# A two-layer cross-attention kernel on one core: unread matmuls are put into TensorE's program at four places

## The chip, the cores and the metric

One Trainium2 chip, one of its cores. The time is device time of one execution in microseconds (us); the kernel before was run three times on the chip, and one further execution was recorded by the hardware profiler. The engines are called as the profile calls them: PE is TensorE's matmuls and PEld its weight loads, DVE is VectorE, ACT is ScalarE, POOL is GpSimd, and SP is the engine that issues most of the transfers (DMAs).

## The reference

32 batches go through two layers. Layer 0 projects `x` and the context with one 128x128 matrix, makes a 512x512 energy matrix for each batch, takes a softmax over it, divides by the column sums, and adds a rectified projection to `x`. Layer 1 is grouped attention with 32 query heads and 8 key heads of 16 columns, an output projection, a residual and a layer norm. Cut to what matters:

```
energy = einsum('bnc,bcm->bnm', x_q, x_k);  attention = softmax(energy) / (1e-07 + column sums)
x      = x + relu(w_t @ (x - x_v @ attention) + b_t)
q, k, v = x @ Wq + bq, ctx @ Wk + bk, ctx @ Wv + bv
out    = softmax(q k^T * 0.25 + mask) v @ Wo + bo
result = layernorm(out + x) * gamma + beta
```

Everything is float32. A product is made of three matmuls on values split into a high and a low part, or of one float32 matmul, which the trace shows as two instructions.

## The kernel before, in words

The 32 batches are worked in 16 pairs. A pair passes through stages: 0 (projection z of the next pair's `x`), 1 (layer 0, keys and values), 2 (queries, scores, softmax, values) and 3 (output projection and layer norm). `iteration(i, ...)` overlaps stage 1 of pair i, stage 2 of pair i-1 and stage 3 of pair i-2. Ahead of the loop there are `first_iteration(-1, ...)`, `first_iteration(0, ...)` and iterations 1 and 2; iterations 3 to 14 are a loop; iteration 15 and `last_pairs` are written out again behind it. In `last_pairs` there is no new pair to overlap with: only stages 2 and 3 of the last pair and stage 3 of the one before.

The order on each engine is written out by hand, and each engine runs its list in order; semaphores tie the lists together. PSUM has eight banks, handed out in a ring: the tables `LAST_WIDE_USES` and so on list in order which product takes the next bank, and `wait_slot` makes an engine wait until the product that held the bank before has been read (the `RELEASE` table tells by whom).

The start. SP issues the loads of `x` for pair 0 (`xs`), `w_qk`, the context (`ys`), `Wk`, `Wv` and all masks (2 MB). PE's first matmul (L772) is the product of `w_qk` with itself; VectorE splits it into `gram_h` and `gram_l` (L1457, L1459) and then splits `xs` (L1464). When `xs` has been split, SP loads the next pair's `xs` (L371, issued from `next_x`). PE goes on with z_project (L783 to L785), two products of the weights (L1109, L1110), the transposes of the context (L830), the energies (L806 to L808), tva_project (L794 to L796), kv_project (L840 to L842) and attend (L821). GpSimd splits the next pair's `xs` (L545, L547) ahead of `add_bias` (L576) and `scale_values` (L583), which attend waits for. SP loads the next pair's `ys` and `Wq` (L374, L429) once `ys` has been split and its transposes are done. After v_transpose (L849) PE reads a flag and branches to a masked or an unmasked version of all that follows.

The end, `last_pairs`, in PE's order: residual_transpose of both halves (L871); q_project 0 and 1 (L861 to L863, 12 matmuls of 256 columns each), which wait for `x2l` of GpSimd (L644); max_scores 0 (L885, 32 rows); q_project 2 and 3; max_scores 1, 2 and 3, whose maxima VectorE takes (L1564) between the low parts of the queries (`ql`, L1557); out_project of the pair before, first half ("wo0" here, L939 to L941, 12 matmuls of 512 columns); max_spread (L900, waits for `mrow` of VectorE, L1579), from which VectorE copies `mrep` (L1585) and SP writes it into `qstack` (L404); out_project of the second half ("wo1"), which waits for `atl` of GpSimd (L649), which waits for `ath` of ScalarE (L1236), which waits for wo0's end; then scores (L914), whose exponentials ScalarE takes (L1220), values (L927), the same for the second half, and last_out_project 0 and 1 (L1075 to L1077), in four groups of three matmuls that each wait for a quarter of `atl` (L720). Behind the last of them VectorE adds the residual, takes the statistics, and works out the root; the output is then stored.

Of the kernel before, what the change touches and what calls it, by code (L numbers as in the profile page):

```python
# [36 lines left out]
P = 128  # L37
B = 32
PAIRS = B // 2
# [51 lines left out]
LAST_GEN_USES = (  # L91
)
LAST_WIDE_USES = (
# [6 lines left out]
)  # L100
GEN_SLOTS, WIDE_SLOTS = 0, 8

# [16 lines left out]
def build_xattn(nc, x, ctx, mask, w_qk, w_v, w_t, b_t, Wq, Wk, Wv, Wo, bo, gamma, beta, columns, consts, out):  # L119
    es = ExitStack()  # L120
    with es:
# [19 lines left out]
        gram_h = sb("gram_h", [P, P], F32R)  # L141
# [120 lines left out]
        wo_in = es.enter_context(nc.semaphore("wo_in"))  # L262
        rows_in = es.enter_context(nc.semaphore("rows_in"))
        allmask_in = es.enter_context(nc.semaphore("allmask_in"))
        one_ready = es.enter_context(nc.semaphore("one_ready"))
        gram_ps = es.enter_context(nc.semaphore("gram_ps"))
        gram_high = es.enter_context(nc.semaphore("gram_high"))
# [74 lines left out]
        def slot(plan, name):  # L342
            return plan[name][0]

        def wait_slot(eng, plan, name, i, have=None):

            _, prev, back = plan[name]
            if prev is not None:
                signal, n, stage = RELEASE[prev]
                if have is not None and have[0] == signal:  # L350
                    if (1 - back - stage) * SEMS[signal] + n <= have[1] * SEMS[signal] + have[2]:
                        return
                wait(eng, signal, i - back + 1 - stage, n)
# [178 lines left out]
        def _(pool):  # L532
            one_col = one.broadcast_to([P, N])
            nc.gpsimd.memset(one[:], 1.0).then_inc(one_ready, 1)
            nc.gpsimd.memset(v2[:], 1.0).then_inc(v2_ones, 1)
            pool.wait_ge(one_ready, 1)

# [229 lines left out]
        def _(pe):  # L767
            mm = nc.tensor.matmul


            pe.wait_ge(wqk_in, 16)
            mm(banks[:, GRAM_BANK, 0:P], wqk_s, wqk_s, start=True, stop=True).then_inc(gram_ps, 1)  # L772
            pe.wait_ge(cst_in, 16)
# [78 lines left out]
            def q_project(q, plan, i, g):  # L852
                name = f"q{g}"
                if g == 0:
                    wait(pe, "x2l_done", q, 1)
                    if isinstance(q, int) and q == 0:
                        pe.wait_ge(wq_ready, 1)
                wait_slot(pe, plan, name, i)
                o = banks[:, slot(plan, name), 0:2 * P]
                for k in range(KC):  # L860
                    mm(o, wq_h[:, k, g], x2h[:, k], start=k == 0, stop=False)  # L861
                    mm(o, wq_h[:, k, g], x2l[:, k], start=False, stop=False)  # L862
                    last = mm(o, wq_l[:, k, g], x2h[:, k], start=False, stop=k == KC - 1)  # L863
                last.then_inc(sem["q_ps"], 1)

            def residual_transpose(q, plan, i, j):
                name = f"r{j}"
                wait(pe, "x2_done", q, j)
                wait_slot(pe, plan, name, i)
                for k in range(KC):  # L870
                    last = nc.tensor.transpose(banks[:, slot(plan, name), bass.ts(k, P)], x2[:, k, j], ident)  # L871
                last.then_inc(sem["r_ps"], 1)
# [23 lines left out]
            def max_spread(q, plan, i):  # L896

                wait(pe, "mrow_done", q, 2)
                wait_slot(pe, plan, "m", i)
                mm(banks[:, slot(plan, "m"), 0:P], mrow[:].rearrange("x t o p j g -> x (t o p j g)"),  # L900
                   ident_r[:], start=True, stop=True).then_inc(sem["m_ps"], 1)
# [29 lines left out]
            def out_project(q, plan, i, j):  # L931
                name = f"wo{j}"
                if isinstance(q, int) and q == 0:
                    pe.wait_ge(wo_ready, 1)
                wait(pe, "atl_done", q, j)
                wait_slot(pe, plan, name, i, have=("atl_done", -2, j))
                o = banks[:, slot(plan, name)]
                for g in range(G):
                    mm(o, ath[:, g], wo_h[:, g], start=g == 0, stop=False)  # L939
                    mm(o, ath[:, g], wo_l[:, g], start=False, stop=False)  # L940
                    last = mm(o, atl[:, g], wo_h[:, g], start=False, stop=g == G - 1)  # L941
                last.then_inc(sem["wo_ps"], 1)
# [94 lines left out]
            def first_iteration(i, plan, s0, s1, s2, s3, masked):  # L1037
# [22 lines left out]
                if s1:  # L1060
# [5 lines left out]
                    attend(i, plan, 1, 1)  # L1066
                    v_transpose(i, plan)

            def last_out_project(j):
                name = f"wo{j}"  # L1070
                wait_slot(pe, END, name, PAIRS + 1)
                o = banks[:, slot(END, name)]
                for g in range(G):
                    pe.wait_ge(last_atl, 4 * j + g + 1)
                    mm(o, ath[:, g], wo_h[:, g], start=g == 0, stop=False)  # L1075
                    mm(o, ath[:, g], wo_l[:, g], start=False, stop=False)
                    last = mm(o, atl[:, g], wo_h[:, g], start=False, stop=g == G - 1)  # L1077
                last.then_inc(sem["wo_ps"], 1)

            def last_pairs(masked):  # L1080
                i, q, plan = PAIRS, PAIRS - 1, LAST
                residual_transpose(q, plan, i, 0)
                residual_transpose(q, plan, i, 1)
                q_project(q, plan, i, 0)
                q_project(q, plan, i, 1)
                max_scores(q, plan, i, 0, masked)
                q_project(q, plan, i, 2)
                q_project(q, plan, i, 3)
                max_scores(q, plan, i, 1, masked)
                max_scores(q, plan, i, 2, masked)  # L1090
                max_scores(q, plan, i, 3, masked)
                out_project(q - 1, plan, i, 0)
                max_spread(q, plan, i)
                out_project(q - 1, plan, i, 1)
                for kv in range(KV):
                    scores(q, plan, i, 0, kv, masked)
                values(q, plan, i, 0, 0)
                values(q, plan, i, 0, 1)
                for kv in range(KV):
                    scores(q, plan, i, 1, kv, masked)  # L1100
                values(q, plan, i, 1, 0)
                values(q, plan, i, 1, 1)
                last_out_project(0)
                last_out_project(1)

            first_iteration(-1, START, True, False, False, False, False)
# [760 lines left out]
```

## Time and profile before

| | us |
|---|---|
| three runs | 785.52, 786.86, 790.73 |
| median | 786.86 |
| span of the profiled execution, first to last instruction | 788.3 |

The page gives no other time of the profiled execution than its span, so the span stands for it; it is 1.44 us above the median of the runs and inside their range. Share of the span in which each engine was busy: PE 94%, PEld 77%, VectorE 76%, GpSimd 73%, ScalarE 61%. [...]

### The profile page before, as it was taken

To read this page: it belongs to the slowest core of one execution; us is meant where nothing else is said; L and a number is where in the kernel's file an instruction comes from. 1 tells how busy PE (TensorE), PEld (TensorE's weight loads), DVE (VectorE), ACT (ScalarE), POOL (GpSimd) and SP (SyncE) were. 2 spreads that over 40 slices of the span, in tenths; PEclk is the share of its full clock that TensorE was granted. 3 is DMA by queue.
4 is the path that set the end of the run, shared out by engine and by line. 5 is a ranking of instruction groups with operands and counts; after the bars stand their busy time and mean duration, and the time that the engine had idled before them with its cause. 6 is when DMAs were issued, how large, how long until landed. Compare 5 with 4: busy or idle time off the path is not lost.

```text
span 788.3 us, 17370 instructions
## 1 busy us (share of the span) xinstructions
PE 738.5 (94%) x5015; PEld 605.9 (77%) x5015; DVE 601.3 (76%) x1047; ACT 481.4 (61%) x1074; POOL 571.8 (73%) x754
## 2 busy tenths in 40 slices
PE   6798999989999999999999999999999999998773
PEld 5686877878788788878878788887878888785642
DVE  5874885958779696878969686887969687795747
ACT  5754749376574947657493866758485775748161
POOL 4885388676877968686896868688796868757054
PEclk9999999999999999999999999999999999999796
DMA  8333251523426152343516134352614334241511
GB/s 306 106 95 91 78 141 55 141 78 120 110 87 163 53 146 82 108 110 96 153 63 153 67 120 110 100 136 73 165 44 139 98 111 119 77 121 61 134 37 60
DMA packets 55755, 84.86 MB, mean 108 GB/s; under 512 B 9520, under 2 KB 29616, under 8 KB 55600
## 3 DMA queue, kind: packets, MB, share of 16 engines
q1 hardware_dynamic: 55008, 84.25, 37.1%
q10 hardware_dynamic: 720, 0.27, 0.2%
q8 instruction: 14, 0.23, 0.1%
q14 instruction: 13, 0.11, 0.0%
HBM read 24.72 MB, written 8.39 MB: 42 GB/s over the span
## 4 chain that ended last, share of the span: by engine, by line
PE 80%; DMA 8%; DVE 3%; issue 3%; POOL 2%; SPq 2%; ACT 1%; DVEq 0%; POOLq 0%; ACTq 0%
PE banks L821 9%; PE banks L914 8%; PE banks L927 7%; DMA qstack<-mrep 5%; PE banks L861 4%; PE banks L939 4%; PE banks L885 4%; PE banks L862 4%; PE banks L863 4%; PE banks L941 3%; PE banks L940 3%; PE banks L808 3%; PE banks L806 3%; PE banks L807 3%; PE banks L794 3%
## 5 line engine op out<-in xcount | busy, mean ns | idle before, releaser
L1564 DVE TENSOR_REDUCE maxima<-banks 128x4 f32<-128x512 f32 x256 | 160.0, 685 | 9.9 <-PE banks L885 8.0
L1220 ACT ACTIVATE prob<-banks 128x512 f32<-128x512 f32 x256 | 134.9, 609 | 37.5 <-PE banks L914 36.4
L576 POOL TENSOR_TENSOR ta<-ta,cb_s 128x516 f32<-128x516 f32 x64 | 77.0, 1203 | 96.5 <-ACT ta L1161 96.5
L1589 DVE RECIPROCAL dens<-dens 128x512 f32<-128x512 f32 x30 | 100.5, 3348 | 50.9 <-DMA dens<-sides 50.9
L821 PE MATMUL banks<-ta,att 128*128 128x130 f32 x1024 | 120.2, 275 | 0.4 <-POOL ta L583 0.4
L821 PEld LDWEIGHTS banks<-ta,att 128*128 128x128 f32 x1024 | 117.9, 190 | 2.5 <-POOL ta L583 0.6
L1153 ACT ACTIVATE att<-banks,negmax 128x512 f32<-128x512 f32 x128 | 88.6, 714 | 21.1 <-DVE negmax L1514 20.8
L1514 DVE TENSOR_REDUCE negmax<-banks 128x1 f32<-128x512 f32 x128 | 85.8, 687 | 12.1 <-PE banks L808 11.9
L1204 ACT ACTIVATE qh<-banks,bq_s 128x256 fp32r<-128x256 f32 x64 | 30.7, 480 | 99.5 <-PE banks L863 99.5
L914 PE MATMUL banks<-qstack,kstack 128*128 128x512 f32 x256 | 80.7, 420 | 10.0 <-DMA qstack<-mrep 9.8
L861 PE MATMUL banks<-x2h,wq_h 128*128 128x256 f32 x256 | 74.6, 292 | 4.1 <-POOL x2l L644 4.1
L1539 DVE SCALAR_TENSOR_TENSOR x<-ta 128x512 f32<-128x512 f32 x32 | 27.9, 871 | 59.3 <-PE banks L871 58.7
L862 PE MATMUL banks<-x2l,wq_h 128*128 128x256 f32 x256 | 72.7, 284 | 0.0
L863 PE MATMUL banks<-x2h,wq_l 128*128 128x256 f32 x256 | 72.7, 284 | 0.0
L649 POOL TENSOR_TENSOR atl<-at,ath 128x512 fp32r<-128x512 f32 x30 | 44.2, 1475 | 33.0 <-ACT ath L1236 33.0
L914 PEld LDWEIGHTS banks<-qstack,kstack 128*128 128x128 f32 x256 | 44.4, 191 | 30.3 <-issue 13.8
L927 PE MATMUL banks<-prob,v 128*32 128x512 f32 x512 | 62.0, 599 | 2.9 <-ACT prob L1220 2.9
L1161 ACT ACTIVATE ta<-banks 128x386 f32<-128x386 f32 x128 | 61.1, 503 | 1.7 <-PE banks L796 1.6
L1167 ACT ACTIVATE x2h<-banks 128x512 fp32r<-128x512 f32 x32 | 17.4, 595 | 60.9 <-PE banks L830 60.9
L861 PEld LDWEIGHTS banks<-x2h,wq_h 128*128 128x128 f32 x256 | 48.9, 191 | 6.5 <-POOL x2l L644 4.4
L939 PE MATMUL banks<-wo_h,ath 128*128 128x512 f32 x120 | 50.8, 423 | 2.9 <-POOL atl L649 2.0
L806 PE MATMUL banks<-zh,yh 128*128 128x512 f32 x128 | 52.8, 413 | 0.0
(177 smaller groups left out, 1997.7 us busy)
## 6 DMA issues: line engine op xcount, KB each, us to landing
qstack<-qh SPq DMA_DIRECT2D x128, 128.0 KB, 2.3
xs<-in_x SPq DMA_DIRECT2D x16, 512.0 KB, 3.6
ys<-in_ctx SPq DMA_DIRECT2D x16, 512.0 KB, 3.6
kstack<-kph SPq DMA_DIRECT2D x128, 64.0 KB, 2.0
qstack<-ql SPq DMA_DIRECT2D x64, 128.0 KB, 2.3
out_x<-late SPq DMA_DIRECT2D x32, 256.0 KB, 2.1
dens<-sides SPq DMA_DIRECT2D x62, 128.0 KB, 2.0
kstack<-kpl SPq DMA_DIRECT2D x64, 64.0 KB, 2.0
```

The source lines that it names most:

```text
L821: last = mm(o, att[:, j, n, bass.ts(m, P)], ta[:, j, n, 0:BW], start=n == 0, stop=n == KC - 1)
L861: mm(o, wq_h[:, k, g], x2h[:, k], start=k == 0, stop=False)
L862: mm(o, wq_h[:, k, g], x2l[:, k], start=False, stop=False)
L863: last = mm(o, wq_l[:, k, g], x2h[:, k], start=False, stop=k == KC - 1)
L914: last = mm(o, kstack[:, j, 2 * p + odd], qstack[:, p, j], start=True, stop=not masked)
L927: last = mm(banks[32 * p:32 * p + 32, slot(plan, name)], v2[:, j, 2 * p + odd], prob[:, 2 * p + odd], start=True, stop=True, tile_position ...
L939: mm(o, ath[:, g], wo_h[:, g], start=g == 0, stop=False)
L1153: nc.scalar.activation(att[:, j, n], banks[:, slot(plan, f"en{j}{n}")], exp_f, bias=negmax[:, j, n:n + 1], accum_out=rowsum[:, j, n:n + 1] ...
L1220: nc.scalar.activation(prob[:, 2 * p + odd], banks[:, slot(plan, f"st{j}{kv}")], exp_f).then_inc(sem["prob_done"], 1)
L1514: nc.vector.tensor_reduce(negmax[:, j, n:n + 1], banks[:, slot(plan, f"en{j}{n}")], AX.X, ALU.max, negate=True).then_inc(sem["negmax_done" ...
L1564: nc.vector.tensor_reduce(maxima[:, 0, :, p, :, g].rearrange("x o j -> x j o"), banks[:, slot(plan, f"mx{g}{p}")].rearrange("x (j o s) -> ...
L1589: nc.vector.reciprocal(dens[:], dens[:]).then_inc(sem["dinv_done"], 1)
```

## The change

GpSimd fills `dens` (128x512) with ones at its start, behind the fill of `one` and ahead of that of `v2`. PE waits for that and runs five float32 matmuls of 256 columns on it, ahead of its wait for `w_qk`. In `last_pairs` PE runs 15 matmuls of 512 columns (`gram_h` with `xh`) behind the residual transposes ("idle0"), 6 behind max_spread ("idle1") and 8 between last_out_project 0 and 1 ("idle2"). Nobody reads the results. Each of the three takes a bank in the ring, so that the later products move on by one to three banks; who takes a bank from a filler doesn't wait for it.

```diff
 LAST_WIDE_USES = (
-    ("r0", 2), ("r1", 2), ("q0", 2), ("q1", 2), ("mx00", 2), ("mx01", 2), ("mx02", 2), ("mx03", 2), ("q2", 2),
+    ("r0", 2), ("r1", 2), ("idle0", 2), ("q0", 2), ("q1", 2), ("mx00", 2), ("mx01", 2), ("mx02", 2), ("mx03", 2), ("q2", 2),
     ("q3", 2), ("mx10", 2), ("mx11", 2), ("mx12", 2), ("mx13", 2), ("mx20", 2), ("mx21", 2), ("mx22", 2),
-    ("mx23", 2), ("mx30", 2), ("mx31", 2), ("mx32", 2), ("mx33", 2), ("wo0", 3), ("m", 2), ("wo1", 3),
+    ("mx23", 2), ("mx30", 2), ("mx31", 2), ("mx32", 2), ("mx33", 2), ("wo0", 3), ("m", 2), ("idle1", 2), ("wo1", 3),
...
     ("st16", 2), ("st17", 2), ("o10", 2), ("o11", 2),
+    ("idle2", 2),
 )
...
+        filler_ready = es.enter_context(nc.semaphore("filler_ready"))
...
         def wait_slot(eng, plan, name, i, have=None):
             _, prev, back = plan[name]
-            if prev is not None:
+            if prev is not None and not prev.startswith("idle"):
...
             nc.gpsimd.memset(one[:], 1.0).then_inc(one_ready, 1)
+            nc.gpsimd.memset(dens[:], 1.0).then_inc(filler_ready, 1)
             nc.gpsimd.memset(v2[:], 1.0).then_inc(v2_ones, 1)
...
+            pe.wait_ge(filler_ready, 1)
+            for _ in range(5):
+                mm(banks[:, 0, 0:2 * P], dens[:, 0:P], dens[:, 0:2 * P], start=True, stop=True)
             pe.wait_ge(wqk_in, 16)
...
+            def keep_clock(plan, name, times):
+                wait_slot(pe, plan, name, PAIRS)
+                for _ in range(times):
+                    mm(banks[:, slot(plan, name)], gram_h[:], xh[:, 0], start=True, stop=True)
...
                 residual_transpose(q, plan, i, 1)
+                keep_clock(plan, "idle0", 15)
                 q_project(q, plan, i, 0)
...
                 max_spread(q, plan, i)
+                keep_clock(plan, "idle1", 6)
                 out_project(q - 1, plan, i, 1)
...
                 last_out_project(0)
+                keep_clock(plan, "idle2", 8)
                 last_out_project(1)
```

## Rows read from the trace of the kernel before

**Rows 1.** The page: span, and granted clock in 40 slices of 19.7 us.

```profile
span 788.3 us, 17370 instructions
PEclk9999999999999999999999999999999999999796
```

**Rows 2.** Windows, the last pairs: stretch and length, busy by engine (instructions), clock, DMA.

```profile
725.55:729.69 4.14, 0.00 (x0) 0.00 (x0) 2.37 (x1) 2.11 (x8) 4.09 (x4) 1.00 0.42 143
729.69:734.32 4.63, 4.63 (x28) 4.49 (x28) 2.16 (x3) 0.47 (x1) 0.00 (x0) 0.63 0.40 101
734.68:737.82 3.14, 3.14 (x32) 3.00 (x28) 2.96 (x6) 0.62 (x2) 0.00 (x0) 1.00 0.48 148
742.67:747.84 5.17, 5.17 (x13) 3.95 (x13) 4.78 (x10) 0.00 (x0) 0.00 (x0) 0.55 0.78 178
747.93:749.96 2.03, 0.00 (x2) 0.01 (x1) 1.58 (x3) 0.63 (x1) 1.32 (x2) 1.00 0.05 13
749.96:754.41 4.45, 4.45 (x12) 3.53 (x13) 0.00 (x0) 0.00 (x0) 2.42 (x2) 0.62 0.03 9
773.59:778.66 5.07, 5.07 (x12) 3.66 (x12) 3.46 (x8) 1.34 (x3) 1.80 (x4) 0.56 0.14 52
```

**Rows 3.** Timeline of PE: start, duration, line, names, form, idle before and its releaser.

```profile
729.69 0.39 PE L861 MATMUL banks<-x2h,wq_h 128*128 128x256 f32 x1 [4.14 <-POOL x2l L644]
...
747.67 0.26 PE L900 MATMUL banks<-ident_r,mrow 128*128 128x128 f32 x1
749.96 0.51 PE L939 MATMUL banks<-wo_h,ath 128*128 128x512 f32 x1 [2.03 <-POOL atl L649]
...
773.59 0.76 PE L1075 MATMUL banks<-wo_h,ath 128*128 128x512 f32 x1 [1.88 <-POOL atl L720]
```

**Rows 4.** Timeline of PE: first and last of twelve matmuls of out_project at full clock, in the loop.

```profile
562.81 0.50 PE L939 MATMUL banks<-wo_h,ath 128*128 128x512 f32 x1
...
565.49 0.40 PE L941 MATMUL banks<-wo_h,atl 128*128 128x512 f32 x1
```

**Rows 5.** Timeline of VectorE and GpSimd, the last pairs.

```profile
747.26 0.29 DVE L1579 TENSOR_REDUCE mrow<-maxima 128x64 fp32r<-128x128 f32 x1
...
776.07 0.46 POOL L720 TENSOR_TENSOR atl<-at,ath 128x128 fp32r<-128x128 f32 x1 [0.80 <-ACT ath L1389]
```

**Rows 6.** The chain of waits in the loop: start, duration, what.

```profile
569.97 3.40 DMA qstack<-mrep
```

**Rows 7.** Timeline, the start, engine by engine (SPq is SP's issue of a transfer).

```profile
0.79 0.53 POOL L535 MEMSET v<- 128x512 f32 x1
5.62 0.80 PE L772 MATMUL banks<-att 128*128 128x128 f32 x2 [5.62 <-DMA att<-in_w_qk]
8.30 0.37 SPq L371 DMA_DIRECT2D xs<-in_x  x1
8.32 0.63 PE L784 MATMUL banks<-xl,gram_h 128*128 128x512 f32 x1
11.30 1.91 PE L830 MATMUL banks<-cst,ys 128*128 128x128 f32 x8
13.30 0.37 SPq L374 DMA_DIRECT2D ys<-in_ctx  x1
28.54 7.41 PE L821 MATMUL banks<-ta,att 128*128 128x130 f32 x64 [0.40 <-POOL ta L583]
```

**Rows 8.** The chain of waits, from the second load of xs on.

```profile
8.30 11.11 DMA xs<-in_x
19.48 1.05 POOL xh L545
```

**Rows 9.** Windows, the start (columns as in Rows 2; the last two are DMA share and GB/s).

```profile
8.00:14.00 6.00, 6.00 (x22) 5.11 (x23) 4.06 (x8) 2.69 (x5) 5.31 (x4) 1.00 0.96 384
```

**Rows 10.** Transfers issued at 8.7 and 13.3 us: KB, us from issue to landing.

```profile
mk<-in_mask SPq DMA_DIRECT2D x1, 128.0 KB, 11.1
...
ys<-in_ctx SPq DMA_DIRECT2D x1, 512.0 KB, 7.9
```

## The prediction

> **What bounds the kernel now.** I read four views, in this order. The page comes first: in a span of 788.3 us PE has its full clock in nearly all slices; what falls below nine tenths lies behind 729 us [rows 1]. So the change can win little, and nearly all of it in the last 60 us. The windows of that stretch come second [rows 2]: 24 matmuls of q_project take 4.63 us at a mean clock of 0.63, and the next 24 take 3.14 us at 1.00 (each window goes from the first of them to the end of the last). Twelve matmuls of out_project take 5.17 us at 0.55 and 4.45 us at 0.62, those of the last projection 5.07 us at 0.56; in the loop twelve run in 2.92 us, counted to where the next can start (2.68 from the first start to the last, and 0.24) [rows 4]. [...] Third, PE's timeline [rows 3]: each of the slow stretches stands close behind an idle one, 4.14 us for GpSimd's x2l, 2.03 us for its atl, 1.88 us for the last atl. The reader is to see that PE waits there for others and then works slowly on what the others wait for. Fourth, the start: the second load of xs takes from 8.30 to 19.41 us, and the chain goes from it over GpSimd to attend at 28.54 us [rows 7, 8].
>
> **The first filler: nothing.** GpSimd's fill of dens costs what that of v2 costs, 0.53 us, so PE can start at about 1.4 us. A float32 product is two instructions; eight passes of 128 columns took 1.91 us at the start [rows 7], 0.21 to 0.24 us each, so ten of 256 columns take 4.2 to 4.8 us and end at 5.6 to 6.2 us. The product of w_qk would have begun at 5.62, so it comes 0 to 0.6 us late, or, if the clock has risen by then, up to 0.2 us early. VectorE's split of xs follows it, and SP's second load of xs follows that. The load is covered: while it waits, the DMA engines are 0.96 busy [rows 9] with requests issued before it, and this load lands 11.1 us after its issue. Without that cover the 0 to 0.6 us would be lost in full. On the other side z_project, the transposes and the energies get faster: PE's work from 8.32 to the end of the transposes at 13.21 would take half of 4.9 us, so they end at most 2.4 us sooner. But attend at 28.54 waits for GpSimd, GpSimd for xs at 19.41 [rows 7, 8]; nothing of this moves those two. I take 0; bounds: 0.6 us lost, 2.4 us won.
>
> At this place the window view prints a clock of 1.00 [rows 9], yet L784 takes 0.63 us [rows 7] where a matmul of that size at full clock takes 0.40 [rows 4]: PE is at the low level there, and the 1.00 only says that no event was recorded. [...]
>
> **Filler idle0, ahead of q_project: 1.5 us.** It starts at 725.55, and 15 matmuls at 0.24 us end at 729.2, before x2l comes at 729.69 [rows 2, 3]. The idle stretch is what covers its 3.6 us; at the low level 15 x 0.42 = 6.3 us would end 2.2 us late, but PE has the high level at 725.55 and up to q_project's start. Its bank was held by a score product that ScalarE read in the iteration before, so it waits for nothing. If the clock stays up, the 24 matmuls take 3.14 instead of 4.63 us: 1.49 us sooner for ScalarE's qh, VectorE's ql and the maxima behind it, which run nearly without a break up to mrow at 747.55 [rows 5]. So wo0 starts at 741.2 and mrow is there at 746.1. Bounds: 0 (the clock falls all the same) and 1.5.
>
> **Filler idle1, between max_spread and wo1.** wo1 may start 2.12 us after the end of wo0 (749.96 less 747.84), because ath and atl lie between. With wo0 from 741.2, ending at 746.35 if it stays as slow as now and at 744.3 if fast, the data for wo1 come at 746.4 to 748.5. max_spread waits for mrow and ends at 746.4 to 746.7, and six fillers behind it add 1.4 us at the high level, 2.5 at the low one. So wo1 starts between 747.9 and 749.2; I take 748.2, as the six keep PE at work until the data are there. wo1 then takes 2.92 instead of 4.45 us, and the scores start at 751.1 instead of 754.41: **3.3 us** sooner, idle0's share included. Bounds: 3.6 (747.9 and fast) and 0.8 (749.2 and still slow). What is late next is mrep: max_spread, VectorE's copy and SP's issue move along, to 747.05 at the latest, and with the loop's 3.40 us [rows 6] it lands at 750.5, still 0.6 us ahead of the scores. Behind the scores come ScalarE's exponentials, transfers and VectorE's reciprocals, none of them set by PE's clock; that block moves as a whole.
>
> **Filler idle2, between the last two projections: 0.9 us.** PE is idle from 771.71 to 773.59 (times of before, all now 3.3 us earlier). Eight fillers take 1.9 us at the high level: no delay. At the low level they take 3.4 us and end at 775.1, 1.5 us late, but the twelve behind them would then be fast: 778.0 against 778.66. If all is fast, the last quarter of atl decides: it is there at 776.53 [rows 5], three matmuls take about 1.0 us, and the end is 777.5, 1.1 us sooner. I take 0.9, since the filler may begin at the low level. Bounds: 1.1 won, 1.5 lost (fillers and projection both slow, 780.2).
>
> The moved banks cost nothing: the products that now follow another one (q2 behind r1, for one) wait for copies that ScalarE makes in the gap ahead of q_project [rows 2], and those behind a filler wait for nobody.
>
> **Sum.** 3.3 + 0.9 = 4.2 us; 788.3 becomes 784.1 us for the profiled execution. That one is 1.44 us above the median. Where the clock falls need not be the same in each execution: if the median run has the same slow stretches, it goes to 786.86 - 4.2 = 782.7; if the 1.44 us were themselves slow stretches, the filled version has none and ends near 784.1. I take the middle, **783.4 us**.
>
> **Rivals.**
> (a) *Only the first gap pays*: in the usual execution out_project and the last projection already have the high level, and only q_project is slow: 1.5 us, 785.4 us. For it: gaps of 1.9 and 2.0 us are short beside 4.14. Against: all three stretches were slow in the one trace there is.
> (b) *Slower: fillers don't hold the clock up.* The place is last_out_project 1, the point the clock level when its data come. If it is still low, idle2 takes 3.4 us in a gap of 1.9 and the projection 5.07 as before: 1.5 us lost. Then idle1 has failed too and is 0 to 0.5 us late (2.5 us in 2.03), and idle0 gives nothing. Sum 1.5 to 2.0 us; with the median, 788.6 us. For it: a mean of 0.55 over wo0 says that PE worked there at the low level for nearly all of 5.17 us [rows 2]. Against: the 0.63 over q_project is a mixture of both levels, so there the clock came back within 4.63 us of plain work.
> (c) *The load of xs is pushed back.* The second ys and Wq are issued when the transposes end, up to 2.4 us sooner, and xs is still under way. If they share the engines evenly with it, xs loses at most those 2.4 us, attend too, and 1.8 us of the 4.2 remain: 785.8. Against: landings follow the order of issue, xs at 19.41, mk at 19.8, ys at 21.2 [rows 8, 10], so a later request takes nothing from an earlier one. [...]
> (d) *The start counts*: if attend were not tied to xs, up to 2.4 us more, 781.0 us. Rows 8 speak against it.
>
> **How the numbers follow.** Forecast 0.78, (a) 0.11, (b) 0.06, (c) 0.03, (d) 0.02. The forecast's own ends are 781.5 (3.6 + 1.1 off the median, and 0.7 for the scatter of a median of runs that spread by 5.2 us) and 785.2 (the worse half of the bounds of idle1 and idle2 costs 1.1 us on 784.1). To take in (a) and (c), and 0.6 for the scatter, the range goes to 786.4; to take in (d), to 781.0. What is left out is (b) and the tails of the others, some 0.15 to 0.2. About 1%, 7.9 us, is what a measurement of this kernel can tell from no change: faster than 779.0 needs nearly twice the sum, 0.03; slower than 794.7 needs more than any rival prices, 0.02; within, 0.95.
>
> **What would show it.** Right: the 24 matmuls of q_project in 3.1 us at 1.00; wo1 in about 2.9 us; scores 3.3 us sooner against q_project's first matmul (21.4 us after it instead of 24.7); the last projection in 4 us, ended by atl; attend still at 28.5 us behind GpSimd. Wrong: q_project starting later than x2l comes; a clock of 0.5 behind any filler; scores waiting for mrep; xs landing later than 19.4 us.

## The result and the profile after

The changed kernel takes 781.65 us (median of 7 runs, 780.07 to 782.88) beside 786.86 us of seven runs of the kernel before on the same chip; the ratio is 0.991, with a 95% interval of 0.9886 to 0.9934. On 788 us that is a gain of 7.1 us (5.2 to 9.0); the two medians differ by 5.2. With the experiments the kernel before ran four times more in batches of 28, 25, 35 and 31 runs, with medians of 788.61, 788.98, 789.37 and 789.05 us, so 786.86 lies low for it. Forecast were 783.4 us and a gain of 4.2. The profiled execution of the changed kernel took 782.26 us, with a span of 780.3.

The page after, span, granted clock and the queue of the instruction fetches (packets, MB, share of the DMA engines), beside [rows 1]:

```profile
span 780.3 us, 17449 instructions
...
PEclk9999999999999999999999999999999999999897
...
q8 instruction: 15, 0.25, 0.1%
```

The windows of the last pairs, columns as in [rows 2], the clock as a share of the full one (the clock records of the 18 profiles of this case have two levels, 1.00 and 0.50, 84 records of each); the first answers to 729.69:734.32 there, then wo0, wo1, the last two groups of last_out_project 0, and the last projection:

```profile
725.50:728.63 3.13, 3.13 (x28) 3.00 (x28) 2.08 (x3) 0.48 (x1) 0.00 (x0) 1.00 0.42 107
736.99:742.19 5.20, 5.20 (x14) 4.04 (x15) 4.77 (x10) 0.00 (x0) 0.00 (x0) 0.54 0.85 194
744.33:747.40 3.07, 3.07 (x13) 2.52 (x14) 0.00 (x0) 0.00 (x0) 2.44 (x2) 1.00 0.04 11
762.70:765.63 2.93, 2.93 (x7) 2.35 (x8) 2.31 (x4) 0.00 (x0) 2.79 (x3) 0.50 0.24 91
767.38:770.40 3.02, 3.00 (x13) 1.99 (x11) 2.60 (x6) 0.67 (x3) 0.92 (x2) 1.00 0.02 6
```

PE's timeline of that stretch, as in [rows 3] (L1078 are the fillers):

```profile
721.02 3.75 PE L1078 MATMUL banks<-xh,gram_h 128*128 128x512 f32 x15
725.50 0.38 PE L867 MATMUL banks<-x2h,wq_h 128*128 128x256 f32 x1 [0.72 <-POOL x2l L647]
736.99 0.77 PE L945 MATMUL banks<-wo_h,ath 128*128 128x512 f32 x1 [0.24 <-DVE maxima L1578]
742.02 0.22 PE L906 MATMUL banks<-ident_r,mrow 128*128 128x128 f32 x1
742.09 1.61 PE L1078 MATMUL banks<-xh,gram_h 128*128 128x512 f32 x6
744.33 0.50 PE L945 MATMUL banks<-wo_h,ath 128*128 128x512 f32 x1 [0.63 <-POOL atl L652]
747.24 1.08 PE L920 MATMUL banks<-qstack,kstack 128*128 128x512 f32 x4
...
765.42 2.12 PE L1078 MATMUL banks<-xh,gram_h 128*128 128x512 f32 x8
767.38 0.40 PE L1086 MATMUL banks<-wo_h,ath 128*128 128x512 f32 x1
```

The reader is to see that the fillers lie in the gaps, that PE is idle for 0.72, 0.63 and 0 us behind them, and that what follows each of them runs at the full clock: q_project in 3.13 us for 4.63, wo1 in 3.07 for 4.45, the last projection in 3.02 for 5.07. wo0 has no filler ahead of it and is as slow as before. From q_project's first matmul to the end of the span it is 780.29 less 725.50, 54.8 us; before it was 788.31 less 729.69, 58.6. That stretch is called the tail here. So 3.8 us of the 8.0 between the two spans lie in the tail. The other 4.2 are there before q_project begins, at 725.50 for 729.69. They are there when idle0 begins, too (at 721.02, where the residual transposes before ended at 725.55), and so lie ahead of every filler but the first.

The start, where that first filler is (L776), as in [rows 7]:

```profile
1.36 3.94 PE L776 MATMUL banks<-dens 128*128 128x256 f32 x10 [1.36 <-POOL dens L537]
6.34 0.49 PE L778 MATMUL banks<-att 128*128 128x128 f32 x2 [1.04 <-DMA att<-in_w_qk]
8.71 0.37 SPq L373 DMA_DIRECT2D xs<-in_x  x1
9.58 0.63 PE L789 MATMUL banks<-xh,gram_h 128*128 128x512 f32 x1
26.94 3.28 PE L827 MATMUL banks<-ta,att 128*128 128x130 f32 x27
```

The chain of waits from xs on, as in [rows 8]:

```profile
8.71 8.63 DMA xs<-in_x
...
17.41 1.09 POOL xh L548
```

The load of xs is issued 0.4 us later than before and lands at 17.34 instead of 19.41; attend starts at 26.94 instead of 28.54. To see how much of the 4.2 us this is, take the first four max_spreads (the transposition of `mrow`, one in each pair's stage 2; from one to the next is called a period here). Before, the first and the fourth:

```profile
62.08 0.33 PE L900 MATMUL banks<-ident_r,mrow 128*128 128x128 f32 x1 [0.35 <-DVE mrow L1579]
...
205.88 0.22 PE L900 MATMUL banks<-ident_r,mrow 128*128 128x128 f32 x1
```

and after:

```profile
60.60 0.33 PE L906 MATMUL banks<-ident_r,mrow 128*128 128x128 f32 x1 [0.36 <-DVE mrow L1593]
...
200.71 0.22 PE L906 MATMUL banks<-ident_r,mrow 128*128 128x128 f32 x1
```

Up to the first it is 1.48 us; over the three periods between them 143.80 against 140.11, **3.69 us**; over the ten periods that follow 454.32 against 454.64, and from there to q_project 69.49 against 70.15, which give 0.98 back. The first three periods are where the unforeseen part is; they run from iteration 1 to iteration 4, and the loop proper begins with 3. In the first of them PE waits for `mrep` longer before than after (in all, times, longest):

```profile
PE banks L914 <- DMA qstack<-mrep: 2.6, 1, 2.6
```

```profile
PE banks L920 <- DMA qstack<-mrep: 1.6, 1, 1.6
```

`mrep` is written by SP, behind its eight copies of `qh`. These copies, ahead of the max_spreads that open the first and the third period (count, shortest, median and longest ns of the issue, first and last start), before:

```profile
L394 SPq DMA_DIRECT2D qstack<-qh x8: 553/592/1437, 55.5 to 60.7; - x8
L394 SPq DMA_DIRECT2D qstack<-qh x8: 578/592/1606, 150.3 to 155.7; - x8
```

and after:

```profile
L396 SPq DMA_DIRECT2D qstack<-qh x8: 554/590/599, 54.0 to 58.4; - x8
L396 SPq DMA_DIRECT2D qstack<-qh x8: 579/592/594, 145.9 to 150.3; - x8
```

One issue in eight takes 1.44 and 1.61 us instead of 0.59 before, none does after. At those two moments, 58.66 and 152.27 us, before has a packet of 16,384 bytes on the queue that the page calls "q8 instruction"; after has its nearest ones at 52.45 and 141.20, ahead of these copies (the second lengthens the issue of a load of xs to 1.28 us). In the DMA view of before from 58.4 to 59.2 us (packets, MB, share):

```profile
q8 instruction: 1, 0.02, 8.6%
```

From 168.47 to 687.52 us, while the loop repeats, before has no such packet. Between two of them TensorE runs 248 instructions on the mean before (seven fetches from 58.66 to 168.47 us), 262 after. So the packets are taken here for TensorE's code, which comes in blocks of 16,384 bytes, some 250 instructions by these counts; e12 below measures it closer. SP pays, by issues that are 0.85 and 1.02 us longer.

In the changed kernel, too, a fetch meets a copy, but later: in the period ahead of the last pair, at 696.46 us, an issue takes 1.99 us beside a fetch at 696.57. Before has none there; this may be a part of the 0.98 us given back.

So two theories stand for the some 4 us beyond the tail. **L, layout**: added instructions move the code behind them, the block fetches fall elsewhere, and off SP's copies. **F, fillers**: the fillers did it themselves, by the first one at the start or by what they do to the clock.

### The profile page after: what moved, and what is told of

Its sections match the earlier page's. It is cut to its first block, busy times and chain, and to the rows that moved or that the text cites. A ratio compares the mean times of both kernels' runs of the same rounds, so it can differ in the third digit from the quotient of the medians.

```text
span 780.3 us, 17449 instructions
## 1 busy us (share of the span) xinstructions
PE 742.1 (95%) x5054; PEld 608.3 (78%) x5054; DVE 599.3 (77%) x1047; ACT 480.6 (62%) x1074; POOL 572.1 (73%) x755
## 4 chain that ended last, share of the span: by engine, by line
PE 82%; DMA 8%; issue 3%; POOL 2%; DVE 2%; ACT 2%; SPq 1%; DVEq 0%; ACTq 0%; POOLq 0%
PE banks L827 9%; PE banks L920 8%; PE banks L933 7%; DMA qstack<-mrep 6%; PE banks L867 4%; PE banks L891 4%; PE banks L945 4%; PE banks L868 4%; PE banks L869 4%; PE banks L947 4%; PE banks L946 4%; PE banks L812 3%; PE banks L814 3%; PE banks L813 3%; PE banks L800 3%; PE banks L801 3%
## 5 line engine op out<-in xcount | busy, mean ns | idle before, releaser
L814 PE MATMUL banks<-zh,yl 128*128 128x512 f32 x128 | 51.0, 398 | 0.0
```

## The experiments

Edits are told against the changed kernel, unless said otherwise; all but e1 are without the first filler, and e4 is the kernel before once more. Each ratio is to the kernel before on the same chip.

### Which filler pays

**e1: the first filler alone.**

```diff
-                keep_clock(plan, "idle0", 15)
-                keep_clock(plan, "idle1", 6)
-                keep_clock(plan, "idle2", 8)
```

> The first filler alone (five matmuls ahead of the wait for w_qk), without the three fillers of the last pair. Theory T (the tail fillers are worth about 4 us, the first filler nothing; the 4 us that the two profiles differ by before q_project of the last pair are scatter between executions): within 0.8 us of before. Rival S (the first filler is worth what the profiles show ahead of attend and in the first iterations): 1.5 to 4 us faster than before. In the trace, T: the second load of xs lands at a time that varies without regard to the filler, and attend follows it; S: attend at about 27 us again.

788.02 us (12 runs), ratio 0.9993 (0.9968 to 1.0019): nothing, as the prediction had it. The rows say why it doesn't even speed up what it precedes:

```profile
1.36 3.92 PE L775 MATMUL banks<-dens 128*128 128x256 f32 x10 [1.36 <-POOL dens L536]
5.87 0.49 PE L777 MATMUL banks<-att 128*128 128x128 f32 x2 [0.59 <-DMA att<-in_w_qk]
...
8.13 0.63 PE L789 MATMUL banks<-xl,gram_h 128*128 128x512 f32 x1
```

```profile
4.40:7.80 3.40, 1.61 (x8) 0.90 (x8) 1.37 (x4) 2.06 (x5) 0.18 (x1) 1.00 0.99 293
7.80:14.60 6.80, 6.23 (x21) 4.97 (x22) 4.42 (x8) 3.06 (x6) 5.70 (x4) 0.50 0.99 364
```

The product of `w_qk` is faster (0.49 for 0.80), z_project at 8 us is not: 0.63, as before, and the starts lie 0.43 us apart in both (in the loop, at 1.00, rows of that size last 0.40 us and start 0.24 apart). Before has its first clock record at 13.5 us, so the 1.00 printed ahead of it is no reading. Here clock events are recorded: the granted clock is up from 4.4 us, and from 7.8 to 14.6 us it is down again, after a stretch in which PE worked for 1.61 of 3.40 us.

**e2: the three fillers of the tail without the first.**

```diff
-            pe.wait_ge(filler_ready, 1)
-            for _ in range(5):
-                mm(banks[:, 0, 0:2 * P], dens[:, 0:P], dens[:, 0:2 * P], start=True, stop=True)
```

> The three fillers of the last pair without the first one. T: as fast as the whole change, 4 to 5 us faster than before; first matmul of the last pair's q_project to the end of the span about 54.8 us (58.6 before). S: only about 3.8 us faster than before, and 1.5 to 4 us slower than the whole change.

781.04 us (6), 0.9907 (0.9872 to 0.9941): the whole gain of the change, 7.3 us, which is more than either theory had. Its tail is 54.0 us.

**e3: idle0 alone. e5: idle0 and idle1. e6: idle2 alone.** In each the other `keep_clock` calls and their bank uses are taken out; e3:

```diff
                 keep_clock(plan, "idle0", 15)
...
-                keep_clock(plan, "idle1", 6)
...
-                keep_clock(plan, "idle2", 8)
```

> Of the three, only the 15 matmuls ahead of the last pair's q_project. By the prediction's step: q_project's 24 matmuls in 3.14 us, 1.5 us of it on the path, so 1.5 us faster than before if out_project and the last projection are as slow as they were; rival (a) of the prediction (only the first gap pays): as fast as with all three fillers, 4 to 5 us faster than before.

> The fillers ahead of q_project and of wo1, without the one between the last two projections and without the first. By the prediction's terms: 0.9 us slower than the three together, that is about 6.5 us faster than before when the three are 7.4; the last projection in about 5 us where the clock falls ahead of it. Rival: idle2 carries more than its 0.9 us (the three are worth more than the 4.2 us of the sum, and idle0 alone gave 4.2), then 2 to 3 us slower than the three.

> Only the filler between the last two projections, in both versions of the code (a shift of 8 matmuls). The prediction's term: 0.9 us faster than before, 0 to 1.1; the last projection ends on atl instead of on TensorE. Rival (it carries more than its term): 2 us or more.

e3: 784.53 us (11), 0.9946 (0.9921 to 0.9971); q_project in 3.13 us. That is a gain of 4.3 us (2.3 to 6.2), more than the term's 1.5 and as much as the rival had for all three; but e2, run beside it, is 3.5 us faster still; one copy fewer that meets a fetch (below) would make 1.1 of that, so the other gaps pay too. e5: 784.41 (8), 0.9919 (0.989 to 0.9949). e6: 789.26 (12), 1.0016 (0.9987 to 1.0045): idle2 alone gives nothing that can be measured, and between e5 and e2 there is 0.0012, less than either interval; whether idle2 is worth its 0.9 us is not settled. These runs do not confirm the prediction's split of its 4.2 us among the fillers.

**e4: the kernel before**, once more.

> The kernel before, once more, for the scatter. T: no difference in the median beyond 0.5 us, and another profile in which the landing of the second load of xs, and the places where the clock falls, differ from the first profile by as much as the changed kernel's did: attend between 26.5 and 28.6 us, q_project of the last pair's first matmul between 725 and 730 us. S: attend again at 28.5 us and q_project at 729 to 730.

788.40 us (12), 1.0005 (0.9981 to 1.003). Its profiled execution has a span of 784.0 us where that of before has 788.3, with the same code: q_project starts at 724.54 instead of 729.69, its tail is 59.5 us long. A single trace of this kernel is good to some 5 us at q_project's start, and to 1 us in the tail's length.

### How the fillers work

**e8: idle0 on 32 rows of the array instead of 128.**

```diff
-                    mm(banks[:, slot(plan, name)], gram_h[:], xh[:, 0], start=True, stop=True)
+                    mm(banks[:, slot(plan, name)], gram_h[rows], xh[rows, 0], start=True, stop=True)
```

(`rows` is 0 to 31 for idle0, 0 to 127 for the others.)

> The three fillers of the last pair, but those ahead of q_project on 32 rows instead of 128, same columns and count, so the same time on TensorE. Theory: any stream of matmuls holds the clock, so as fast as the three fillers, q_project in 3.14 us. Rival W: matmuls on 32 rows don't count in full (before, max_scores on 32 rows ran ahead of wo0 and the clock stayed low): the clock falls, q_project takes 4 to 4.7 us, 1 to 2 us slower than the three fillers.

785.42 us (12), 0.9938 (0.9911 to 0.9965): 4.4 us behind e2 by the medians, 2.4 by the ratios. The filler and the window of q_project:

```profile
720.33 3.76 PE L1074 MATMUL banks<-xh,gram_h 32*128 32x512 f32 x15
```

```profile
724.61:729.21 4.60, 4.60 (x28) 4.47 (x28) 2.10 (x3) 0.47 (x1) 0.00 (x0) 0.63 0.40 102
```

PE is as long at work as with 128 rows (3.75 us), and the clock falls all the same; q_project takes 4.60 us as without a filler. That a filler fills the time isn't enough. The tail is 55.5 us, 1.5 longer than in e2.

**e9: 30 in place of 15 ahead of q_project.**

> The three fillers of the last pair with 30 instead of 15 matmuls ahead of q_project: they take 7.0 us from the end of the residual transposes and end about 2.9 us after x2l is there. Theory (q_project's start is on the path to the end, one for one): 2.9 us slower than the three fillers. Rival: there is slack behind q_project: 0 to 1 us slower.

786.71 us (12), 0.9966 (0.9941 to 0.9991): 5.7 us behind e2 by the medians, 4.7 by the ratios; 2.9 were expected.

```profile
721.60 7.24 PE L1073 MATMUL banks<-xh,gram_h 128*128 128x512 f32 x30
728.67 0.28 PE L862 MATMUL banks<-x2h,wq_h 128*128 128x256 f32 x1
...
768.37 3.61 PE L1073 MATMUL banks<-xh,gram_h 128*128 128x512 f32 x8
```

15 end 0.72 us before their successor may start; 30 take 3.5 us more and so push it back by some 2.8. The third row shows the other way in which a filler costs: those ahead of the last projection meet the low level here (0.52 over them), and take 3.61 us in place of 2.12.

**e7: more fillers**: 11 between max_scores 1 and 2, 8 inside last_out_project 0, and idle1 (7 of them) ahead of max_spread.

```diff
                 max_scores(q, plan, i, 1, masked)
+                keep_clock(plan, "idle3", 11)
                 max_scores(q, plan, i, 2, masked)
...
+                keep_clock(plan, "idle1", 7)
                 max_spread(q, plan, i)
-                keep_clock(plan, "idle1", 6)
...
+                    if (j, g) == (0, 2):
+                        keep_clock(LAST, "idle2", 8)
```

> The three fillers of the last pair, and two more gaps filled: 11 matmuls between max_scores 1 and 2, ahead of wo0, and 8 between the second and third group of last_out_project 0; the six of idle1 become seven and stand ahead of max_spread, between wo0 and its wait for mrow. If wo0 was slow only because the clock fell in the 2.6 us gap ahead of it, wo0 takes 2.9 us instead of 4.5 to 5.2, wo1 starts right behind max_spread, and the scores come 0.6 to 1.3 us sooner against q_project than with the three fillers, then bound by the landing of mrep: 0.5 to 1.5 us faster than the three fillers, and a scatter of the tail under 1 us. Rival: the two gaps are covered (mrow and atl set the times): no difference beyond 0.3 us.

782.04 us (6), 0.9906 (0.9871 to 0.9941). wo0 and wo1 are both fast now:

```profile
735.71:738.75 3.04, 3.04 (x13) 2.50 (x14) 3.04 (x6) 0.00 (x0) 0.00 (x0) 1.00 0.87 201
740.88:743.96 3.08, 3.08 (x13) 2.18 (x12) 1.58 (x3) 0.00 (x0) 2.44 (x2) 1.00 0.07 21
```

and the scores start 19.7 us behind q_project's first matmul, 2.1 us sooner than in the change. Yet the tail is 54.3 us and the time no better than that of e2: before the first group of the last projections PE now waits 1.08 us for `atl`, and it waits for `atl` again behind the fillers in the middle (0.51 us) and behind idle2 (0.21). The gain went into the next wait.

### Fillers or layout

PE's code holds two versions of `last_pairs`, and all else behind the branch; the masked one, which does not run here, lies ahead of the unmasked one, which does. So code can be lengthened without running.

**e10: fillers only in the version that doesn't run**: 29 matmuls and 29 weight loads ahead of the code of the loop, and nothing else.

```diff
-                for _ in range(times):
+                for _ in range(times if masked else 0):
```

> The three fillers stand only in the masked version of the code, which is not executed here; the unmasked version runs as before. So nothing is filled, but the unmasked code lies 29 matmuls with their 29 weight loads further on in TensorE's program. Theory L (2 to 3 us of the gain come from where TensorE's code is fetched: in the kernel before a 16 KB block of it arrives while SP issues the copies of the queries in iterations 1 and 3, and one of those issues then takes 1.4 to 1.8 us instead of 0.6): 1.5 to 3 us faster than before, the fetch near 150 us earlier than those issues. Rival N (scatter): within 0.8 us of before.

786.24 us (12), 0.9976 (0.9947 to 1.0004). The copies of `qh` ahead of the first and the third period:

```profile
L395 SPq DMA_DIRECT2D qstack<-qh x8: 554/592/1657, 55.6 to 61.1; - x8
L395 SPq DMA_DIRECT2D qstack<-qh x8: 582/591/597, 149.0 to 153.4; - x8
```

The first still meets a fetch, the third doesn't any more. The kernel runs the same instructions as before; 1.9 us were gained by the ratio, but the interval still holds no gain.

**e11: fillers only in the version that runs.**

```diff
-                for _ in range(times):
+                for _ in range(times if not masked else 0):
```

> The three fillers stand only in the unmasked version, which is executed; where the unmasked code begins is as before. Theory L: only the fillers' own 4 to 4.5 us, 784 when before is at 788.5, and the slow issues in iterations 1 and 3 are there as before. Rival N: as fast as with the fillers in both versions, 7 to 7.5 us faster than before.

785.87 us (12), 0.9963 (0.9935 to 0.9992), 4.4 us less gain than e2 by the ratios. Its tail is 54.0 us, as short as e2's; both copies meet their fetches (1.54 and 1.39 us).

**e12: the masked version longer by 128 matmuls and 128 loads**, 256 instructions, about one block by the counts above, and nothing filled.

```diff
-                keep_clock(plan, "idle0", 15)
+                keep_clock(plan, "idle0", 114, masked)     # as in e10: in the masked version alone
```

> Nothing is filled in the executed code; the masked version, not executed, is longer by 128 matmuls with their weight loads, 256 instructions of 64 bytes, just one block of 16 KB. Theory L: the blocks' edges fall where they fell before, so no gain: within 0.8 us of before, and the slow issues in iterations 1 and 3 are back. If the shift alone helped without regard to the edges, the gain of the 29 would come again.

788.53 us (12), 1.0006 (0.9979 to 1.0034): nothing, and both copies are hit, with issues of 1.60 and 2.24 us. e10 and e12 ran side by side, 12 runs each, and carry out the same instructions; by the means of their runs e12 is 2.7 us slower (0.8 to 4.6). So it is not that the code is longer, and it fits that what counts is where its blocks begin. The fetches from 76.85 to 167.19 us of e12 come when PE has run 396, 554, 671, 773, 900 and 985 matmuls, in e4, the kernel before, at 396, 553, 671, 773, 900 and 985, in e10 at 396, 486, 626, 741, 873 and 977. (The profile of before has them at 397, 531, 672, 783, 900 and 986.) So a shift by 256 instructions puts the blocks back, as one block would (16,384 bytes, 64 for each instruction by that estimate).

**e13, e14, e15: the three fillers, and the masked version longer by 64, 100 and 128 in all.**

```diff
                 keep_clock(plan, "idle0", 15)
+                lengthen(masked)      # 35, 71 or 99 more matmuls, in the masked version alone
```

> The three fillers of the tail without the first one; the version of the last pairs that does not run (with the mask) is longer by 35 more matmuls, so the code of the version that runs stands 64 matmuls and 64 weight loads later than before. Theory L (fillers give about 4 us in the tail, and the distance by which the later code is moved gives or takes some 3 us in the loop, by where TensorE's code blocks are fetched beside SP's copies): the fetch now at 58.7 us comes some 12 us sooner; 5 to 8 us faster than the kernel before. Rival F (all is the fillers' own doing): as the three fillers alone, whatever the distance, 7 to 8 us faster.

> As the run with 64, with 100 in place of 64. Theory L: between 3.5 us (a fetch falls on one of SP's copies of q in an iteration of the loop) and 8 us (none does) faster than before, and the trace of its loop shows which. Rival F: 7 to 8 us faster.

> The same with 128 in place of 64: a distance of exactly one block of TensorE's code, so that the blocks begin and end in the loop where they do in the kernel before. Theory L: the fillers' share alone, 3 to 4.5 us faster than before, with SP's issue of the first copy of qh slow again (1.4 to 2.2 us) near 58 and 151 us. Rival F: 7 to 8 us faster, as with the three fillers alone.

e13: 782.84 us (12), 0.9932 (0.991 to 0.9953). e14: 784.87 (12), 0.9958 (0.9933 to 0.9982). e15: 784.79 (12), 0.9961 (0.9935 to 0.9986). e15 fills all three gaps, has the tail of 54.0 us, and wins 3.1 us (1.1 to 5.1), not F's 7 to 8: F falls. The fairest pair is e13 and e15: one chip, 12 runs each side by side, the same instructions carried out, and only the code that doesn't run is longer. By the means of their runs e15 is 1.7 us slower (0.7 to 2.7). Its copies, and PE's wait for `mrep`, are those of before:

```profile
L395 SPq DMA_DIRECT2D qstack<-qh x8: 554/592/1343, 54.1 to 59.2; - x8
...
L395 SPq DMA_DIRECT2D qstack<-qh x8: 581/592/1905, 147.0 to 152.7; - x8
```

```profile
PE banks L915 <- DMA qstack<-mrep: 2.5, 1, 2.5
```

**e16: the fillers of e7, the masked version longer by 64.**

```diff
                 keep_clock(plan, "idle0", 15)
+                lengthen(masked)      # 15 more beside the 49 of e7
```

> The run with more fillers (between the first and the second pair of maxima, in front of the scores' maxima and in both halves of the last projections) and a distance of 64. Both theories: the tail as in that run, 54.3 us from the first matmul of q_project to the end. Theory L: 5 to 8 us faster than before, beside the run with 64 within 1.5 us. Rival M (a full clock everywhere in the tail pays): 1.5 us or more ahead of the run with 64.

780.61 us (8), 0.9902 (0.9863 to 0.994): the lowest median of all, 2.2 us under e13, with a tail of 52.9 us. But e7 against e2 showed no such difference, and the interval overlaps that of the changed kernel; that it beats it is not shown.

In all 18 profiled executions together, 70 issues of SP behind the first 30 us take over 1 us, and every one begins within 0.35 us of the start of a fetch on q8. None of the 10,215 other issues there takes so long, 43 of them as near to a fetch. So a long issue is the mark of a fetch; a copy with one is called hit here.

All 18 profiled executions, sorted by how many of the first three periods have ahead of them a copy of `qh` whose issue takes over 1 us (times from the first to the fourth max_spread):

```
copies hit   kernels                                                  three periods, us    mean
0            after, e7, e8, e9                                        138.85 to 140.11    139.4
1            e2, e10, e13, e16                                        141.06 to 142.86    141.9
2            before, e1, e3, e4, e5, e6, e11, e12, e14, e15           141.82 to 144.78    143.0
```

The ten periods behind them take 453.4 to 455.0 us in all 18. So the two fetches together go with 3.6 us; a single execution is not good to better than 1.7, by which before and e4, the same code, differ (143.8 and 142.1). What carries it is the wait for `mrep`: of the 54 periods, the 20 in which PE waits over 2 us for it take 47.4 to 51.7 us, 48.7 on the mean, the other 34 take 45.6 to 47.2, 46.5 on the mean. A copy was hit ahead of 19 of the 20, and of 5 of the 34.

A part of it is the clock again. In 9 of the 20 periods with a long wait the granted clock is at 0.50 for a while from about the wait on; in none of the 34. Those 9 take 49.5 us on the mean, the other 11 take 48.0, with waits as long (2.6 us). The first period of before is one of the 9; its stretch behind the wait, columns as in [rows 2]:

```profile
68.10:71.50 3.40, 2.87 (x8) 2.42 (x9) 0.00 (x0) 2.07 (x5) 3.24 (x4) 0.50 0.00 0
```

The tail, from q_project's first matmul to the end:

```
fillers      kernels                       us                   mean
none, first  before, e1, e4, e10, e12      57.6 to 59.6         58.7
idle0        e3                            56.0
idle0, 1     e5                            55.0
idle2        e6                            56.1
three        e2, after, e11, e13 to e15    54.0 to 54.9         54.4
more         e7, e16                       54.3, 52.9
```

Added up, a kernel with three fillers and no copy hit should win 4.3 + 3.6 = 7.9 us (the change: 7.1, from 5.2 to 9.0), with one hit 5.4 (e13 5.4; e2 7.3, from 4.7 to 10.1), with both hit 4.3 (e11 2.9, e14 3.3, e15 3.1; each interval holds 4.3), without fillers and one hit 1.1 (e10: 1.9). Two kernels don't follow: e5, both hit and a tail of 55.0, should win 3.7 and won 6.4 (4.0 to 8.7); e6, both hit and 56.1, should win 2.6 and won nothing (a loss of 3.6 to a gain of 1.0). These are sums of single executions, one for each kernel.

## Why the prediction was wrong

**The step that failed** is the first: "the change can win little, and nearly all of it in the last 60 us", and with it the sum of 3.3 + 0.9, which has no term for anything ahead of the last pair. Every added instruction was priced where it runs; it was not asked where the code behind it comes to lie. The change puts 29 matmuls with their loads into a version that doesn't run, and as many into the one that does, and ten of each at the start; with that the block fetches have left SP's copies, and the first three periods are 3.7 us shorter in the two traces, 3.6 by the means of the table. That the place of code does this is shown without fillers by e10 and e12, and with them by e13 and e15. The rows were there to be seen: the issue of 1.44 us among eight of 0.59, and the wait of 2.6 us behind it. They weren't read, since the step looked at the tail and the start only. The page's digits helped to hide them: a 9 is 0.90 or more of a slice of 19.7 us, and the 3.4 us at 0.50 from 68.1 us on leave their slice at 9.

**The three fillers: right as a sum.** Forecast were 3.3 + 0.9 us; the tails are shorter by 3.8 us in the two profiles, and by 4.3 on the mean. q_project took 3.13 us (3.1 were forecast), wo1 3.07 (2.9); the scores start 21.7 us behind q_project (21.4). idle0's 1.5 us is what its window shows, but on the clock idle0 alone won 4.3 (2.3 to 6.2), so its size by itself is not confirmed. That wo0 stays slow was allowed for. idle1 ended 0.63 us ahead of its data, and the clock stayed up all the same (1.00 over wo1).

**idle2: right in the trace, not by itself on the clock.** The last projection took 3.0 us, ended by `atl` in e2 (3.96 us long) and started late by the fillers in the profile of after; e6 shows no gain of it alone.

**The first filler: right** (e1), and so was "nothing of this moves those two", on xs and attend; its ten passes took 3.94 us where 4.2 to 4.8 were reckoned. That xs landed 2.1 us sooner in after needs no doing of the change: it lands at 17.68 us in e4, which is the code of before, and at 18.47 in e1, which has the filler. The first max_spread comes at 59.73 us in e4 and at 62.08 in before.

**The rivals.** (a), only the first gap pays, falls by wo1's 1.38 us, and by e2 being faster than e3. (b), fillers don't hold the clock up, falls for full rows and holds for 32 (e8); its slow idle2, reckoned at 3.4 us, came about in e9. What was read for and against it is in before's trace: the clock is at 0.50 for the first 4.63 of wo0's 5.17 us, and in q_project from 730.28 to 733.67 us alone. (c) and (d) fall by e1. None of them had the code's place.

**The base.** The prediction set a span, 788.3 us, against a time, 786.86, and called the difference 1.44. The changed kernel's profiled execution took 782.26 us with a span of 780.3, so some 2 us lie around it, and the execution before was some 3.4 us above its median. The median of three runs was itself 2 us under that of later ones. So 783.4 us lay 1.8 us from the result while the gain was mis-sized by 2.9 (4.2 against 7.1; against its own base of 786.86 the 783.4 stood for 3.5). That closeness is luck: the low base hid part of the miss. The rivals mix two bases as well: (a) and (b) are taken off 786.86, (c) and (d) off 783.4.

What stays open: why an issue on SP takes longer when a block of TensorE's code is fetched beside it, and why 5 of 24 hits cost no wait over 2 us. How 2.2 us come of a delay of some 1 us is seen in part. In before's first period the wait is 1.05 us longer than after, and the five scores behind it take 2.47 us in place of 1.40, at the granted clock of 0.50 shown above. e15 waits as long, its clock stays up, and its five scores take 1.40. But the 11 periods without the fall are still 1.5 us longer than the 34.

Also open is what sets the moment of a fetch. Distance alone doesn't: at 29 the first fetch of e10 and e2 stayed on its copy (58.76 and 56.36 us), while e8, which has as many instructions as e2 in both versions, fetches at 53.22, ahead of its copies. So which kernel has which copy hit is known for the executions that were traced; whether it is so in each of a kernel's runs is not shown.

## To carry to other kernels

Matmuls that nobody reads bought back a fallen clock here (1.00 for 0.63 over q_project) where TensorE waits 2 to 4 us ahead of a chain that ends the kernel, on 128 rows (on 32 they did not) and where they ended before the data came; 15 too many cost as much as the 15 gave, or more (4.7 us against 4.3 by the ratios). When an edit adds or removes instructions on an engine whose code is fetched while it runs (14 packets of 16,384 bytes before), look at where its block fetches fall beside short transfers that others wait for, in the queue of the instruction fetches and in the longest issue of a row of equal ones, and run the edit once with the code moved and nothing added. A page's digit of 9 can hide a stretch of 3.4 us at half the clock. Judge a gain of under 1% by several layouts, or it is the layout that is measured.

## What the hardware showed

The 35 copies of `qh` in the 18 profiles whose issue by SP took over 1 us, 1.1 to 2.2 in place of 0.59, all began within 0.35 us of a fetch of TensorE's code. Code that never ran, 29 matmuls and their loads, went with one such copy less (e10), and 256 instructions left both hit (e12). A stream of 15 matmuls on 32 rows, with PE busy throughout, left the granted clock at 0.63 over the 24 that followed, where the same stream on 128 rows left it at 1.00. And one kernel's executions differ by more than the change is worth: 784.4 to 794.1 us in one batch of 31. The granted clock goes with it: its mean over the execution was 0.985 in the fastest of these and 0.972 in the slowest; in the changed kernel's seven it was 0.984 to 0.990.
